# Value matmuls of an attention batch in two blocks of six slots, with eight buffers of exponentials

**Profile.** One profiled execution on the slowest core, in us unless ns is written; L12 is line 12 of the kernel. 1 busy time (PEld: TensorE's weight loads), 2 busy tenths in 40 slices (PEclk: granted clock), 3 DMA queues, 4 the chain that ended last, 5 costly groups with the idle time before them and its releaser, 6 DMA issues. The chain is left out here.

```text
span 1098.0 us, 28115 instructions
## 1 busy us (share of the span) xinstructions
PE 933.6 (85%) x9336; PEld 768.3 (70%) x9336; DVE 800.9 (73%) x1526; ACT 578.1 (53%) x1188; POOL 599.3 (55%) x665
## 2 busy tenths in 40 slices
PE   3588888888663899999999999999884799999996
PEld 2577777778552677777777777777663588888886
DVE  3588888888747776677767777767663878888885
ACT  1566665755321566776666767666663223333332
POOL 4767668766657655556555566655301544333343
PEclk9699999999985999999999999999997799999998
DMA  4110101100134776676766676666521100000001
GB/s 130 34 27 18 34 17 33 33 17 17 35 86 121 174 178 151 170 177 154 177 161 157 164 178 164 162 164 168 140 49 54 47 5 22 22 21 20 19 19 34
DMA packets 84132, 97.54 MB, mean 89 GB/s; under 512 B 33074, under 2 KB 77172, under 8 KB 80884
## 3 DMA queue, kind: packets, MB, share of 16 engines
q1 hardware_dynamic: 84068, 96.73, 34.8%
HBM read 68.67 MB, written 27.87 MB: 88 GB/s over the span
## 5 line engine op out<-in xcount | busy, mean ns | idle before, releaser
L1122 ACT ACTIVATE PT<-bank 128x448 f32<-128x448 f32 x384 | 206.8, 550 | 142.1 <-PE bank L1006 138.8
L1088 DVE TENSOR_REDUCE nm<-bank 112x1 bf16<-112x375 f32 (+1 forms) x352 | 246.8, 723 | 33.4 <-PE bank L993 32.1
L993 PE MATMUL bank<-KS,QS 126*112 126x375 bf16 x512 | 148.2, 343 | 18.8 <-DVE nm L1088 11.0
L1006 PE MATMUL bank<-QS,KS 127*128 127x112 bf16 x1536 | 139.2, 213 | 7.0 <-DMA QS<-mT 4.5
L1518 POOL TENSOR_TENSOR hT<-h,hT 128x448 fp32r<-128x448 f32 x64 | 79.2, 1271 | 103.7 <-DVE hT L123 103.7
L123 POOL CAST kp<-kf 128x375 bf16<-128x375 f32 x64 | 45.7, 715 | 153.5 <-ACT kf L1157 139.4
L1006 PEld LDWEIGHTS bank<-QS,KS 127*128 127x128 bf16 x1536 | 98.1, 98 | 42.2 <-ACT PT L1122 8.4
L130 PEld LDWEIGHTS bank<-w,hT 128*112 128x112 f32 x768 | 92.0, 175 | 12.5 <-issue 6.0
L130 PE MATMUL bank<-w,hT 128*112 128x256 f32 x768 | 96.8, 281 | 3.3 <-POOL hT L1518 3.1
L971 PE MATMUL bank<-PT,V 128*17 128x112 f32 x3072 | 98.7, 261 | 0.3 <-ACT aT L1127 0.2
L130 PE MATMUL bank<-xp,w 128*128 128x448 f32 x384 | 92.3, 376 | 1.0 <-DVE w L1444 1.0
(11 more groups left out here) (180 smaller groups left out, 2084.2 us busy)
## 6 DMA issues: line engine op xcount, KB each, us to landing
k_parts<-kp SPq DMA_DIRECT2D x32, 562.5 KB, 4.9
KS<-k_parts SPq DMA_DIRECT2D x32, 562.5 KB, 5.4
KS<-k_parts SPq DMA_DIRECT2D x32, 375.0 KB, 6.1
ctxr<-in_ctxT SPq DMA_DIRECT2D x32, 187.5 KB, 4.5
KS<-k_parts SPq DMA_DIRECT2D x32, 187.5 KB, 6.2
q_parts<-qp SPq DMA_DIRECT2D x16, 336.0 KB, 3.6
QS<-q_parts SPq DMA_DIRECT2D x32, 168.0 KB, 5.7
xT<-in_xT SPq DMA_DIRECT2D x16, 224.0 KB, 2.9
```

What stands on the lines that cost most here:

```text
L993: mm = pe.matmul(mx_bank[bank_of(g, h - first)][0:S, 0:SC], QS[kk][jj][0:SHIFT_ROW, h, :], KS[kk][jj][0:SHIFT_ROW, h, :], start=True, stop ...
L1006: mm = pe.matmul(st_bank[slot % 2][:, i * S:(i + 1) * S], KS[k][j][:, u * 4 + i, CHUNK[c]:CHUNK[c] + 128], QS[k][j][:, u * 4 + i, :], star ...
L1088: dve.tensor_reduce(nm[:, first:first + n], src, AX.X, ALU.max, negate=True).then_inc(s["max_done"], 1)
L1122: act.activation(PT[(j * SLOTS + slot) % RING][:, :], st_bank[slot % 2][:, 0:W], ACT.Exp).then_inc(s["pt_done"], 1)
```

**Old kernel.**

| What | Value |
|---|---|
| median of 3 runs | 1101.99 us (1101.46 to 1105.13) |
| profiled execution: time, span | 1099.81 us, 1098.0 us |
| TensorE matmul, weight load busy | 933.6 us (85%), 768.3 us (70%) |
| VectorE, ScalarE, GpSimd busy | 800.9 us (73%), 578.1 us (53%), 599.3 us (55%) |
| from 280 to 840 us (cross attention): TensorE busy | 493.22 of 560 us |
| from 280 to 840 us: VectorE, ScalarE busy | 384.00, 347.22 us |
| from 500 to 520 us: TensorE, VectorE busy | 19.35, 15.64 of 20 us |
| granted TensorE clock from 500 to 520 us, and from 280 to 840 us | 1.00, 0.96 |
| one batch, from its first block of value matmuls to the next batch's (500.32 to 515.18 us) | 14.86 us |

**Task.**

```python
qh = (q @ Wq + bq).reshape(B, LQ, HEADS, D_K).transpose(0, 2, 1, 3)
kh = (k @ Wk + bk).reshape(B, LKV, HEADS, D_K).transpose(0, 2, 1, 3)
vh = (v @ Wv + bv).reshape(B, LKV, HEADS, D_K).transpose(0, 2, 1, 3)
scores = jnp.einsum('bhqd,bhkd->bhqk', qh, kh) * scale
attn = jax.nn.softmax(scores, axis=-1)
out = jnp.einsum('bhqk,bhkd->bhqd', attn, vh)
concat = out.transpose(0, 2, 1, 3).reshape(B, LQ, D_MODEL)
return concat @ Wo + bo
```

**Modification.** The value matmuls are issued in two blocks of six slots: in slot 7 the batch's own slots 0 to 5, and in slot 1 of the next batch its slots 6 to 11. The ring of exponential buffers has eight in place of six. In front of its attention loop, behind the wait for the weights, TensorE issues 48 increments of a semaphore that nobody waits for.

```diff
+LEAD = 48
-    RING = 6
+    RING = 8
+    BLOCK = SLOTS // 2
             pe.wait_ge(s["w_here"], NW)
+            for _ in range(LEAD):
+                apart(pe, m)
                         if slot == 1 and there(b - 1, B):
-                            for c in range(CHUNKS):
-                                weigh(b - 1, k if j else nk, 1 - j, SLOTS - CHUNKS + c)
-                        elif slot % CHUNKS == 1 and slot > 1 and there(b, B):
-                            for c in range(CHUNKS):
-                                weigh(b, k, j, slot - 1 - CHUNKS + c)
+                            for n in range(BLOCK):
+                                weigh(b - 1, k if j else nk, 1 - j, BLOCK + n)
+                        if slot == 1 + BLOCK and there(b, B):
+                            for n in range(BLOCK):
+                                weigh(b, k, j, n)
```

**After the run.** The kernel now needs 3.2% more time.

The changed kernel took 1138.07 us (median, 1137.19 to 1139.23) against 1103.13 us before: 1.0317 times as long, with a 95% interval of 1.0294 to 1.0339. The lines of the changed file lie 4 further down (L1092 is L1088 of before), and the value matmuls are L975.

The account below looks back on a forecast made before the run. VectorE's row maxima and TensorE were taken to alternate as the limit, slot by slot. Two enlarged blocks at 0.53 us each over 32 batches add 34 us, less some 2 us at the ends: 1134 us, range 1110 to 1143.

Parts of the forecast that it names:

- Slot 1 is TensorE's: Attention stage, slot 1: VectorE ran dry 0.15 us before its reduction, so three more slots delay everything behind by 0.53 us.
- The block out of slot 10: Slot 10: the removed block stood in a reduction's shadow, scores behind it still waiting 0.23 us, so it becomes idle time.
- Slot 7 is TensorE's too: Slot 7: VectorE idled 3.28 us until the output projection came, so three more slots cost another 0.53 us.
- The block out of slot 4: Slot 4: removal gives nothing back; VectorE works without a break and TensorE's loads already waited 0.49 us in slot 5.
- the strongest way to the other side: Value matmuls' weight loads: half as many blocks save 11.5 of 22.9 us idle, giving 1090 us; chance of faster 0.14.
- Twice 0.53 us in each of 32 batches, less 2 us for the ends: Whole attention stage: slots 1 and 7 add 34 us over 32 batches, less some 2 us in first and last batches.
- Nothing changes outside the stage: Outside the attention stage: the predicted sum holds only the batches' added time and no term for anything else.
- The increments stand where TensorE waits for its first operands: Ahead of TensorE's attention loop: the 48 increments fall in its wait for the first operands and cost about nothing.
- Exponentials do not wait for buffers: Ring of exponential buffers: its eight buffers hold all that the new order keeps, so exponentials do not wait.

**Why the prediction was right, and where it was off.**

The prediction was 1134 us, slower, with a range of 1110 to 1143 us; the kernel took 1138.07 us, 35 us above before. The main cause is a lost overlap in the steady part of the attention stage. The two enlarged blocks of value matmuls stand where TensorE is the limit, and the two removed ones had filled time in which TensorE waits for VectorE's row maxima (and in slot 4 also for ScalarE). The period of a batch rose from 14.85 to 16.00 us, and the stage, from its first copy of the value bank to its last, by 32.1 us.

- **Slot 1 is TensorE's, so three more slots there delay the reduction and all behind it by 0.53 us.** Right. VectorE's idle time ahead of that reduction rose from 0.15 to 0.74 us. With only slot 1 grown to six slots (and slot 10 emptied) the kernel took 1122.61 us against 1101.55 us, and the period rose by 0.60 us.
- **The block out of slot 10 becomes idle time.** Right. Without it TensorE waited 0.67 us there for the reduction, with the full change and with slot 1 alone. With row maxima over 96 of the 375 context tokens, which take VectorE out of the way, the same removed block gave back 0.54 us; so it was VectorE's reduction that had swallowed it.
- **Slot 7 is TensorE's too.** Right. VectorE's idle time until the output projection came rose from 3.28 to 3.93 us. With only slot 7 grown (and slot 4 emptied) the typical batch was 0.6 us longer; the whole time was 1132.91 us, and in its profiled run two stalls of some 7.5 us came on top.
- **The block out of slot 4 gives nothing back, since VectorE works without a break and TensorE waits for it in slot 5.** The outcome is right, the reason incomplete. Emptying the slot uncovered a second wait, for ScalarE's copy of a value projection out of the bank. With the short row maxima the changed order still cost 19 us (1102.04 against 1083.14 us). TensorE then waited 17.7 us of a 400 us stretch for that copy, and the time from slot 4's row scores to its value projection was 1.10 us without the block and 1.12 us with it. With the blocks of slots 4 and 7 put back to three slots each and slot 1 still at six, TensorE waited 1.9 us for the copy and the kernel took 1086.76 us.
- **TensorE is the limit everywhere and every block costs a switch, which gives 1090 us** (the strongest way to the other side). It fell. Shorter reductions alone made the kernel before 18.4 us faster (1083.14 against 1101.55 us), so TensorE was not the limit everywhere. The idle time ahead of the weight loads of value matmuls did fall, from 22.9 to 8.4 us, and yet the kernel became slower. Even with the short maxima, the 0.54 us that slot 10's block gave back did not exceed the 0.56 us that slot 1's larger block took.
- **Twice 0.53 us in each of 32 batches, less 2 us for the ends, is 32 us.** The mechanism is right and the sizes are off in part. Six slots run 1.34 us where three ran 0.77 us, so 0.57 us more in place of 0.53; that makes 1.14 us a batch, and the steady period grew by 1.15 us. At that rate the 31 periods from first to last copy would have grown by 35.7 us; they grew by 32.1 us, since the first and last batches grew less. So the block was sized too small and the allowance for the ends too small as well, and it is in part luck that the two errors cancel.
- **Nothing changes outside the stage** (the sum has no term for it). In the profiled runs another 5.3 us lie ahead of the stage's first copy. The last transposes of the stage before, whose code the change leaves alone, already came at 335.89 us, for 330.49 us. In the six further runs they came between 332.74 and 337.76 us, and at 332.81 us with only the reductions of the kernel before shortened. The kernel before itself varied from 1099.23 to 1107.83 us in 13 runs. What moves these transposes stays open, and the moved value matmuls are not shown to.
- **The increments stand where TensorE waits for its first operands and cost about nothing.** The cost is not refuted, the place is slightly off. Without them the changed kernel took 1134.90 us, 1.0273 times the kernel before, against 1.0317 with them, and the intervals overlap. They come after the wait for the weights and delayed the first value projection (13.6 us after the last transposes, for 6.3 us). What they fill is a later wait: the stage's first key projection came 18.84 us after the transposes with them and 19.62 us without.
- **Exponentials do not wait for buffers.** Right: 170.2 of their 175.6 us of idle time ended with TensorE's scores.

The Trainium skill, page "Perfetto Trace Analysis", section "Identifying Performance Opportunities", says to look for the gaps on the most contended engine and to find what blocks it there, and warns that busy share misjudges TensorE. The trace agrees: TensorE was 97% busy from 500 to 520 us of the kernel before (19.35 of 20 us), and yet shortening VectorE's work took 18.4 us off.

**What to carry to other kernels.**

Where two engines hand work back and forth, each going through its own list in order, a block of independent matmuls is filler: its best place is where its engine waits anyway. Merging blocks loses time where the freed place was such a wait, and in this kernel it gained none where it was not. Read the timeline slot by slot for who waits on whom last, and price a moved block in full at the place where it lands, if its engine is the limit there, and at the place that it leaves as zero when the instruction behind it already waits. A removed filler can bare more than one wait, so taking away the first (shorter maxima here) need not win the time back.

**What the runs showed of the hardware.**

With six slots in slot 7 only, TensorE stood still for 6.02 us at 555.8 to 561.8 us and for 5.80 us at 687.7 to 693.5 us, both between slot 11 of one batch and slot 0 of the next and eight batches apart, waiting for nothing the profile names:

```profile
561.81 0.55 PE L1010 MATMUL bank<-QS,KS 127*128 127x112 bf16 x4 [6.02 <-issue]
```

The page of that run has more instruction traffic than any other run here (packets, MB, share):

```profile
q8 instruction: 54, 0.88, 0.3%
```

All the others, before and after among them, have 36 packets and 0.59 MB there. Two of these packets, 0.03 MB, lie within each stall. So code was fetched during the stalls (for which engine, the profile does not say); what makes this order of the same matmuls need it was not tried. The Trainium skill, page "Runtime: NRT & Kernel Launch", section "Instruction fetch mechanics", says that code comes in blocks of 16 KiB and that a taken branch to code outside the window makes the engine wait for a fetch. The size agrees with the 0.03 MB of two packets; that a branch was the reason no run here shows.

Two smaller findings. In the steady part of the changed kernel every fourth batch took 16.3 us where the others took 16.0 us, at the rhythm of TensorE's loop body of four batches; in the kernel before, no such step shows. And 48 increments in a row delayed TensorE's next matmul by 7.3 us (13.6 us after the last transposes, and 6.3 us both in the kernel before and in the changed kernel without the increments), about 0.15 us each.
